# One shared block of scores for the first and last key block, split by GpSimd; query evictions on ScalarE

**Profiler page.** How to read it: one execution, slowest core, us unless ns; L and a number is a source line. 1 busy time by engine, 2 the same in 40 slices (tenths; PEclk the granted TensorE clock), 3 DMA queues, 4 the chain that set the end, 5 groups by cost and what they waited for, 6 DMA issues and landing times.

```text
span 3057.4 us, 40749 instructions; the slowest of 8 cores (3049.9 to 3057.4 us)
## 1 busy us (share of the span) xinstructions
PE 2876.5 (94%) x15808; PEld 1379.2 (45%) x15808; DVE 947.3 (31%) x1850; ACT 611.8 (20%) x1158; POOL 159.1 (5%) x144
## 2 busy tenths in 40 slices
PE   1577999998899999999999999999999999999999
PEld 1243555554444444444444444444444444444444
DVE  3343877777766401112322011111111111101111
ACT  1121567775523320000000000000000000000000
POOL 1002000000000000000000000000000000000000
PEclk9988999999999999999999999999999999999999
DMA  9949454539445953674876657677355364825763
GB/s 169 190 83 115 61 75 65 76 44 136 98 147 146 172 73 29 45 65 34 76 86 44 99 75 93 90 98 61 29 39 44 28 49 35 62 21 69 95 84 77
DMA packets 259019, 242.91 MB, mean 79 GB/s; under 512 B 6032, under 2 KB 235536, under 8 KB 252432
## 3 DMA queue, kind: packets, MB, share of 16 engines
q0 software_dynamic: 227728, 146.91, 51.4%
q1 hardware_dynamic: 31104, 93.39, 9.6%
HBM read 500.42 MB, written 37.75 MB: 176 GB/s over the span
## 4 chain that ended last, share of the span: by engine, by line
PE 88%; DMA 4%; DVE 3%; issue 2%; another core or an unknown queue 1%; ACT 1%; DVEq 0%; POOL 0%; ACTq 0%; POOLq 0%; SPq 0%
PE PSf L798 22%; PE PSf L763 22%; PE PSf L755 22%; PE PSf L644 7%; PE PSf L635 5%; PE PSf L729 2%; PE PSf L714 2%; DMA wa<-wmod 2%; PE PSf L692 2%; PE PSf L619 1%; PE PSf L610 1%; DMA sah<-wmod 1%; PE PSf L543 1%; ACT s_p L1177 1%
## 5 line engine op out<-in xcount | busy, mean ns | idle before, releaser
L755 PE MATMUL PSf<-h2b,gu 128*128 128x512 bf16 x3072 | 694.4, 379 | 0.0
L763 PE MATMUL PSf<-h2b,gu 128*128 128x512 bf16 x3072 | 694.4, 379 | 0.0
L798 PE MATMUL PSf<-d,fuse 128*128 128x512 fp8e4 x3072 | 663.4, 379 | 2.3 <-DVE fuse L1039 2.3
L1039 DVE SCALAR_TENSOR_TENSOR fuse<-PSf,gsus,sy 128x512 bf16<-128x512 f32 x192 | 144.2, 751 | 1120.9 <-PE PSf L763 1116.7
L798 PEld LDWEIGHTS PSf<-d,fuse 128*128 128x128 bf16 x3072 | 300.4, 98 | 365.2 <-issue 3.3
L763 PEld LDWEIGHTS PSf<-h2b,gu 128*128 128x128 fp8e4 x3072 | 300.6, 98 | 362.4
L755 PEld LDWEIGHTS PSf<-h2b,gu 128*128 128x128 fp8e4 x3072 | 300.2, 98 | 361.9 <-issue 2.3
L1199 ACT ACTIVATE sy<-PSf,gsus 128x512 bf16<-128x512 f32 x192 | 132.4, 690 | 1487.9 <-PE PSf L755 1487.9
L644 PE MATMUL PSf<-wos,at 128*128 128x512 bf16 x1024 | 231.0, 383 | 0.0
L1081 DVE TENSOR_TENSOR yt<-PSf,gb_b 128x512 f32<-128x512 f32 x64 | 44.3, 692 | 563.5 <-PE PSf L798 532.4
L993 DVE TENSOR_REDUCE negmax<-PSf 128x1 f32<-128x640 f32 (+4 forms) x256 | 188.6, 737 | 54.2 <-PE PSf L702 52.8
(11 more groups left out here) (95 smaller groups left out, 1546.1 us busy)
## 6 DMA issues: line engine op xcount, KB each, us to landing
wb<-wmod POOLq DMA_DIRECT2D x12, 2048.0 KB, 20.6
gu<-gw POOLq DMA_DIRECT2D x24, 1024.0 KB, 18.3
gu<-uw POOLq DMA_DIRECT2D x24, 1024.0 KB, 28.3
d<-dw POOLq DMA_DIRECT2D x48, 512.0 KB, 9.9
xs<-x SPq DMA_DIRECT2D x16, 1024.0 KB, 9.3
x1c<-x SPq DMA_DIRECT2D x16, 1024.0 KB, 7.0
x1s<-x1c SPq DMA_DIRECT2D x16, 1024.0 KB, 4.9
yx<-x1s SPq DMA_DIRECT2D x64, 256.0 KB, 4.7
```

The lines of the kernel that those rows point to most:

```text
L755: mm = e.matmul(bank(g % 2 * 2), gu8[:, p % 2, 0, kc, mi * 128:(mi + 1) * 128], h2b[tt][:, kc, :], start=(kc == 0), stop=(kc == 15))
L763: mm = e.matmul(bank(g % 2 * 2 + 1), gu8[:, p % 2, 1, kc, mi * 128:(mi + 1) * 128], h2b[tt][:, kc, :], start=(kc == 0), stop=(kc == 15))
L798: mm = e.matmul(bank(tc), fuse[:, m, tc * 128:(tc + 1) * 128], d8[g % 8][:, mi, :], start=(m == 0), stop=(m == NM - 1))
L1039: e.scalar_tensor_tensor(fuse[:, m, tt * 512:(tt + 1) * 512], bank(g % 2 * 2 + 1), gsus[:, 48 + m:49 + m], sy[:, g % 2, :], ALU.mult, ALU. ...
```

**Starting point.**

| | before |
|---|---|
| runs, median (lowest to highest) | 3165.18 us (3062.39 to 3223.49) |
| profiled execution, its own time | 3058.95 us |
| its span on the slowest core | 3057.4 us (all cores 3049.9 to 3057.4) |
| busy TensorE, VectorE, ScalarE, GpSimd | 2876.5, 947.3, 611.8, 159.1 us |
| chain that ended last | TensorE 88%, DMA 4%, VectorE 3%, ScalarE 1% |
| granted TensorE clock, mean of a core | 0.987 to 0.990 |

**Reference program.**

```python
sa, ca, ga, sb, cb, gb = split(silu(c) @ wmod)          # ga, gb kept away from 0
h = layernorm(x) * (1 + ca) + sa
q, k, v = h @ Wq, h @ Wk, h @ Wv                          # 16 heads, 4 key heads, 128 wide
k_prev, v_prev = the 512 tokens before                    # windows of WIN = 512
allowed = where(c < WIN, c > r, c - WIN <= r)             # r: row in window, c: key of 1024
scores = where(allowed, q @ k.T / sqrt(128), -1e30)
x = x + ga * ((softmax(scores) @ v) @ Wo)
h = layernorm(x) * (1 + cb) + sb
x = x + gb * ((silu(h @ gate) * (h @ up)) @ down)         # weights in fp8, with scales
```

**Modification.** For quads with five key blocks the first and the last block of scores are put into one block: VectorE copies the scores of the last block over those of the first where the last block is allowed (a predicated copy in PSUM), so maximum, exponential, normalisation, transposes and their eviction deal with four blocks. No masks are added by matmul for these quads. After the transposes of a quad GpSimd multiplies the shared block by two 0/1 masks, into a fifth block and in place, and TensorE's product with v over five blocks moves one slot back. GpSimd's loads are issued in the order of the plan, with the splits between them. The query evictions of the loop move from VectorE to ScalarE.

```diff
+def score_blocks(qc):
+    return min(qc + 1, 4)
+JOINED = [sum(key_blocks(i % 16) == 5 for i in range(k)) for k in range(65)]
...
 # GpSimd
+        def split(k):
+            e.wait_ge(at_te, 4 * (k + 1))
+            p0 = s_pt[:, k % 2, 0, :, :]
+            last, first = (s_tm[:, i, :].unsqueeze(1).broadcast_to([128, 4, 128])
+                           for i in range(2))
+            e.tensor_tensor(s_pt[:, k % 2, 4, :, :], p0, last, ALU.mult
+                            ).then_inc(at_s0, 1)
+            e.wait_ge(at_s0, JOINED[k + 1])
+            e.tensor_tensor(p0, p0, first, ALU.mult).then_inc(at_sp, 1)
...
+        for m in range(NSL):
+            if m >= 6 and (m - 6) % 4 == 0 and m - 6 < 256:
+                k = (m - 6) // 4
+                if key_blocks(k % 16) == 5:
+                    e.wait_ge(d_m, 32)
+                    split(k)
+            for tile, lo, hi in PLAN[m]:
...
+                    loads_behind(tile)
 # TensorE
                 if nb == 5:
-                    e.matmul(PSf[:, o + 512:o + 640], ql,
-                             k_fm[g][:, qc * 128:(qc + 1) * 128],
-                             start=True, stop=False, skip_group_check=True)
-                    e.matmul(PSf[:, o:o + 128], id_bf[:, :], s_mask[:, 0, :],
-                             start=False, stop=True, skip_group_check=True)
-                o += 128 * (nb - 1)
-                e.matmul(PSf[:, o:o + 128], id_bf[:, :], s_mask[:, 1, :],
-                         start=False, stop=True, skip_group_check=True
-                         ).then_inc(at_qk, 1)
+                    mm = e.matmul(PSf[:, o + 512:o + 640], ql,
+                                  k_fm[g][:, qc * 128:(qc + 1) * 128],
+                                  start=True, stop=True, skip_group_check=True)
+                else:
+                    o += 128 * (nb - 1)
+                    mm = e.matmul(PSf[:, o:o + 128], id_bf[:, :], s_mask[:, 1, :],
+                                  start=False, stop=True, skip_group_check=True)
+                mm.then_inc(at_qk, 1)
...
-                nb = key_blocks(it // 4 % 16)
+                nb = score_blocks(it // 4 % 16)
...
-            if m >= 6 and (m - 6) % 4 == 0 and m - 6 < 256:
-                k = (m - 6) // 4
+            if m >= 7 and (m - 7) % 4 == 0 and m - 7 < 256:
+                k = (m - 7) // 4
...
-                e.wait_ge(at_te, 4 * (k + 1))
+                if nb == 5:
+                    e.wait_ge(at_sp, JOINED[k + 1])
+                else:
+                    e.wait_ge(at_te, 4 * (k + 1))
 # VectorE
-                w = 128 * key_blocks(m // 4 % 16)
+                w = 128 * score_blocks(m // 4 % 16)
                 e.wait_ge(at_qk, m + 1)
+                if key_blocks(m // 4 % 16) == 5:
+                    o = m % 2 * 1024
+                    e.copy_predicated(PSf[:, o:o + 128], s_mask[:, 0, :].bitcast(U16),
+                                      PSf[:, o + 512:o + 640]).then_inc(at_jn, 1)
+                    e.wait_ge(at_jn, 4 * JOINED[m // 4] + m % 4 + 1)
                 e.tensor_reduce(negmax[:, m % 2:m % 2 + 1],
...
-                    q_evict(*tile[1:])
-                elif tile[0] == "wo":
+                    continue
+                if tile[0] == "wo":
 # ScalarE, at the end of slot m
+            for tile, lo, hi in PLAN[m]:
+                if tile[0] == "q" and hi == 16:
+                    j, r = tile[1:]
+                    t = IDX[tile]
+                    e.wait_ge(dt_mm, t + 1)
+                    e.activation(q_fm[:, j % 2, r, :], bank(6 + t % 2), AF.Identity,
+                                 bias=0.0, scale=-QSCALE).then_inc(dt_fr[t % 2], 1)
```

More of the change, by code:

```diff
@@ L12 @@
 F8 = mybir.dt.float8e4
+U16 = mybir.dt.uint16
 AF = mybir.ActivationFunctionType
@@ L142, in build @@
     mask = dram("mask", [128, 2, 128], F32, "ExternalInput")
+    tmask = dram("tmask", [128, 2, 128], F32, "ExternalInput")
     yout = dram("y", [T, D], F32, "ExternalOutput")
@@ L217, in build @@
     sy = sb("sy", [128, 2, 512], BF16, O_Q + 19456)
+    s_tm = sb("s_tm", [128, 2, 128], BF16, O_Q + 22272)
     h2b = [sb("h2b0", [128, 16, 512], BF16, O_B),
@@ L295, in build @@
     at_av = sem("at_av")
+    at_jn = sem("at_jn")
+    at_sp = sem("at_sp")
+    at_s0 = sem("at_s0")
     at_ae = sem("at_ae")
@@ L421, in gpsimd_program @@
         e.dma_start(s_mask[:, :, :], mask).then_inc(d_m, 16)
+        e.dma_start(s_tm[:, :, :], tmask).then_inc(d_m, 16)
         def load_ca(s):
@@ L461, in gpsimd_program @@
                             ALU.add).then_inc(kb_p, 1)
[L462 to L478, removed]
-            else:
[L480 to L483, removed]
+        def split(k):
[7 more added lines that the diff above has]
+            e.tensor_tensor(p0, p0, first, ALU.mult).then_inc(at_sp, 1)
@@ new lines, in loads_behind @@
+        def loads_behind(tile):
+            e.wait_ge(dt_mm, done(*tile))
+            if tile[0] == "q" and tile[1] < 12:
+                load_mod(*(MODS[6] if tile[1] == 7 else (GA_, 0)))
+            elif tile[0] == "q":
+                s = tile[1] - 12
+                e.dma_start(wos[:, s, :, :], slab(wo, s * 512)).then_inc(d_wo[s], 16)
+            elif tile[1] == GA_:
+                load_mod(GA_, tile[2] + 1)
+            elif tile[1:] == MODS[5]:
+                load_wb(0, wq, 1024)
+            elif tile[1:] == MODS[7]:
+                load_wb(1, wq, 1536)
+            else:
+                load_mod(*MODS[MODS.index(tile[1:]) + 1])
@@ new lines, in gpsimd_program @@
+        for m in range(NSL):
[5 more added lines that the diff above has]
+            for tile, lo, hi in PLAN[m]:
+                if hi == 16 and tile[0] == "m" and tile[1:] != (GA_, 3):
+                    loads_behind(tile)
+                elif hi == 16 and tile[0] == "q" and tile[2] == 3 and (
+                        tile[1] in (7, 11) or tile[1] >= 12):
+                    loads_behind(tile)
@@ L679, in tensor_program @@
                     e.wait_ge(kb_d, 1)
-                    e.wait_ge(d_m, 16)
+                    e.wait_ge(d_m, 32)
                     e.wait_ge(ln_ea, 32)
@@ L693, in tensor_program @@
                          k_fm[g][:, c0 * 128:(c0 + n) * 128],
-                         start=True, stop=False, skip_group_check=True)
+                         start=True, stop=(nb == 5), skip_group_check=True)
                 if nb == 5:
-                    e.matmul(PSf[:, o + 512:o + 640], ql,
-                             k_fm[g][:, qc * 128:(qc + 1) * 128],
-                             start=True, stop=False, skip_group_check=True)
-                    e.matmul(PSf[:, o:o + 128], id_bf[:, :], s_mask[:, 0, :],
-                             start=False, stop=True, skip_group_check=True)
-                o += 128 * (nb - 1)
-                e.matmul(PSf[:, o:o + 128], id_bf[:, :], s_mask[:, 1, :],
-                         start=False, stop=True, skip_group_check=True
-                         ).then_inc(at_qk, 1)
+                    mm = e.matmul(PSf[:, o + 512:o + 640], ql,
[6 more added lines that the diff above has]
+                mm.then_inc(at_qk, 1)
             if todo:
@@ L997, in vector_program @@
                 it = m - 1
-                w = 128 * key_blocks(it // 4 % 16)
+                w = 128 * score_blocks(it // 4 % 16)
                 e.wait_ge(at_ex, it + 1)
@@ L1005, in vector_program @@
                                 ALU.mult).then_inc(at_nm, 1)
-            if m >= 7 and (m - 7) % 4 == 0 and m - 7 < 256:
-                k = (m - 7) // 4
+            if m >= 8 and (m - 8) % 4 == 0 and m - 8 < 256:
+                k = (m - 8) // 4
                 g, qc = k // 16, k % 16
@@ L1164, in scalar_program @@
                 quad = it // 4
-                nb = key_blocks(quad % 16)
+                nb = score_blocks(quad % 16)
                 e.wait_ge(at_tr, it + 1)
@@ L1220, in _host_consts @@
     mask[:, 1, :] = np.where(j <= i, 0.0, BIG)
-    return mask, np.eye(128, dtype=np.float32)
+    tmask = np.stack([i <= j, i > j], 1).astype(np.float32)
+    return mask, tmask, np.eye(128, dtype=np.float32)
 def kernel(**inputs):
@@ L1226 @@
     x = f32(inputs["L0_attn_x"])
-    mask, ident = _host_consts()
+    mask, tmask, ident = _host_consts()
     cols = lambda a, n: f32(np.asarray(a, np.float32).reshape(n, 128).T)
@@ L1242 @@
         "mask": mask,
+        "tmask": tmask,
     }
```

**Outcome.** Change in run time: +1.0%.

The changed kernel is slower. Its time is 1.0101 times that of the kernel before, 95% interval [1.0087, 1.0114]: about 31 us more, 3094.55 us median of 12 runs against 3062.0 us of 12. (In some executions of either kernel the chip granted the cores of a die a lower clock for longer; all ratios here leave those out, and so ratios are to be compared, not medians.)

A forecast was written before the change was run, and what follows sets the result against it. TensorE was taken to bound the attention stage: 36 us of its matmuls leave, about 18 us are given back, so from the profiled 3058.95 us the forecast was 3041 us, range 3008 to 3160.

The forecast's parts named there:

- The saving: TensorE in the attention loop: three matmuls fewer in each of 192 slots, about 0.062 us each, 36 us at most.
- I give back half of the gain for the fuller VectorE and such waits: about 18 us: Attention loop: VectorE's net +0.1 us a slot, and its normalisation waiting behind splits, were to cost half of 36 us.
- 81% busy: VectorE's share in the attention stretch before the change, 40.3 of 50 us; the forecast said it gets no lighter.
- what leaves TensorE shortens the stage until another engine is as full: Attention stage: TensorE, busy 48.4 of 50 us, sets the pace, so work removed there shortens it.
- a two-input split at twice this price: GpSimd splits at 5.5 us a quad: products wait some 2.5 us in 48 quads, 120 us, ending near 3145 us.
- may wait now and then behind a split: VectorE's normalisation held at times by a GpSimd split; no size of its own, part of the 18 us given back.
- The query evictions: 60 evictions of 0.682 us go from VectorE to ScalarE, which was to stay below TensorE and VectorE.
- the 1.00 of the stretch that it read: TensorE's granted clock in the 50 us attention stretch of the kernel before, from which the forecast took its engine shares.

**Why the prediction was wrong.**

The forecast was 18 us faster: 36 us of TensorE work saved, of which half would be given back. The kernel got about 31 us slower. The main cause: the predicated copy on VectorE and GpSimd's splits together made the attention loop 61.3 us longer (means of the cores), against some 34 us that the rest of the change took off it. The measured time lies inside the stated range (3008 to 3160 us), but the mechanism did not put it there: the range reached that far for other reasons, products waiting for late splits among them.

- **The saving was right.** Three matmuls less in each of 192 slots, at 0.062 us each, were to bring 36 us. With both the predicated copy and the splits left out of the changed kernel, all else kept, it took 0.9889 [0.9872, 0.9905] of the time before, about 34 us less, and the attention loop fell from 499.8 to 466.3 us. TensorE's busy time in the loop fell by 31 us, though more of it lay at the lower of the two levels of its granted clock (1.2 instead of 2.4 GHz): 21.7 us after 11.2 (busy time in the stretches at that level, mean of the cores). If work at the lower level takes twice as long, an estimate, that hides 5 us, and the saving was the 36 us forecast.
- **What failed is "I give back half of the gain for the fuller VectorE and such waits: about 18 us".** The copy and the splits gave back 61.3 us in the loop (466.3 to 527.6), in about equal parts. Leaving out the copy alone, or the splits alone, brought the changed kernel to 0.9988 and 0.9983 of the time before, some 35 us down each time.
- **The copy was priced well and weighed wrongly.** It was guessed at 0.288 us and measured 288 ns, with some 0.1 us until the maximum starts, as guessed. The step from this to the time went by shares: VectorE "81% busy" and not full, so a little more work would mostly vanish. But TensorE takes its matmuls in a fixed order, and the transposes of a slot stand in it: when normalised rows come late, all behind them waits, however idle VectorE is on average. So it did not hold that what leaves TensorE shortens the stage until another engine is as full: from 600 to 650 us TensorE was busy 45.9 of 50 us (48.4 before) and VectorE 39.3 (40.3). With the copy but no splits, TensorE waited 31.0 us in the loop for normalised rows (mean of the cores), with neither 12.1; the loop was 26.8 us longer. VectorE was busy only 77% of that loop (381.1 of 493.1 us), less than the 80% before the change (397.5 of 499.8): its share did not tell of the loss. How much of it is the copy's own time and how much the wait for its end was not separated.
- **The splits were cheaper than thought, but cost by the way that was given little weight.** Two splits were priced at 2.7 us a quad and took 2.3. The products' waiting for them, on which the forecast's way to a slower kernel rested ("a two-input split at twice this price"), hardly happened: 2.4 us from 350 to 980 us of the changed kernel. With the splits made on a scratch tile that nobody reads, the changed kernel stayed at 1.0106 [1.0077, 1.0136]. What they cost is the normalisation, VectorE's scaling of the rows that TensorE transposes next. It "may wait now and then behind a split", the forecast said; in fact 22 of 114 (480 to 760 us, slowest core) were held to 1.00 to 1.29 us each, against 0.35 undisturbed. Four more were held by GpSimd's issuing of a DMA. The mean rose to 524 ns, against 369 without splits, and VectorE was busy 414.5 us in the loop, against 381.1 without them.
- **The query evictions** were rightly counted as harmless: moved to ScalarE alone, they left the kernel at 0.9988 [0.9975, 1.0001].
- **A second loss came with the first.** Of the 61.3 us, 43.2 are TensorE idle (25.0 to 68.2), and 18.1 are the same matmuls taking longer (441.3 to 459.4 us busy). The mean granted clock in the loop was 0.976 with few waits and 0.956 with many, where the forecast kept the 1.00 of the stretch that it read. The clock accounts for part of the 18.1 us: TensorE was busy at the lower level for 42.0 us of the loop in the changed kernel, for 21.7 with neither copy nor splits, and half of the difference is about 10 us, an estimate as above. Where the other 8 us come from is open. A stretch at each level, one behind the other, on the slowest core of the changed kernel (columns: stretch, us, busy us and instructions of TensorE, its weight loads, VectorE, ScalarE and GpSimd, TensorE's granted clock with 1.00 for 2.4 GHz, DMA share, GB/s):

```profile
576.50:583.30 6.80, 5.33 (x74) 3.36 (x72) 5.55 (x14) 4.86 (x12) 1.15 (x1) 1.00 0.01 2
583.30:590.15 6.85, 6.45 (x43) 3.41 (x44) 4.92 (x14) 2.53 (x6) 2.36 (x2) 0.50 0.12 12
```

The Trainium skill (SBUF — State Buffer, "SBUF: two separate sides") says that VectorE in a 2-port mode and GpSimd share one pair of ports by an exclusive lock: whoever comes second is blocked for the whole of the other's instruction. The trace does not name the normalisation's mode, but its times agree: normalisations that begin up to 0.3 us into a split of 1.15 us take 1.0 to 1.3 us instead of 0.35, and in the other order four splits that begin 0.06 to 0.15 us behind a normalisation take 1.22 to 1.30 us. The same page, under "A bandwidth-pool intuition that's wrong (but worth ruling out)", puts the end of the blocking at some 115 ns after VectorE's instruction for the reverse case, a DMA whose descriptors GpSimd has to write. For VectorE behind GpSimd the trace has its own number: the held normalisation ends 0.14 to 0.16 us after the split.

What stays open: with the copy left out, the splits still cost 24.9 us in the loop (491.2 against 466.3 us with neither) although they hold up hardly any normalisation. The trace shows TensorE waiting 12.0 us for split blocks there (mean of the cores), and 7.3 us more of busy time than with neither; that this is the mechanism was read, not tried.

**What to carry to other kernels.**

Price an operation added to a chain of engines by what it does to the latency of the next thing that the in-order bottleneck engine takes, not by whether its own engine has busy share to spare. Before elementwise work goes to an idle GpSimd, look at which bf16 SBUF-to-SBUF operations of VectorE it will coincide with: the same multiplications cost about 3 us in one kernel here and some 35 us in another, and their timelines differ in when a normalisation begins within a multiplication. Work that leaves the bottleneck is a gain only while the bottleneck stays fed.

**What the runs showed of the hardware that was not expected.**

The hold-up between GpSimd and VectorE goes with the phase of the two, as the timelines read; the phase alone was not varied. The same two multiplications of 128x512 bf16 per quad left VectorE's normalisation at 404 ns in the kernel before (395 without them; 1.0011 of its time) and lifted it from 369 to 528 ns in the changed kernel with a scratch tile. Of the normalisations that meet a multiplication of 1.15 us, most begin about 0.95 us into it in the first, while the long ones of the second begin 0.02 to 0.24 us into it. In the changed kernel without the copy most begin at 0.9 us, and the mean is 376 ns.

GpSimd's issuing of a DMA holds the normalisation as well: those that begin 0.3 to 0.4 us into an issue of 1.14 to 1.21 us take 0.91 to 1.01 us, in the kernel before as in the changed one.

GpSimd's two-input multiplication took 1.15 to 1.16 us for 512 columns, 2.3 ns a column, less than the 2.7 ns of its one-input addition in the same kernels (5458 ns for 2048 columns). The Trainium skill (GPSIMD Engine Reference, "Elementwise — side-by-side cycle accounting") has about 2.6 cycles an element for a two-input add; at the 1.2 GHz used there that is an estimate of 1.11 us, and the trace agrees.

TensorE's granted clock in the loop was 0.989 with 28 us idle of 500 (before), 0.970 with 40 of 493 (no splits) and 0.956 with 68 of 528 (changed kernel). Idle time alone does not set it: with neither copy nor splits only 25 us of 466 were idle, less than before the change, and it was 0.976.
